# Weighted rows summed by accumulating transposes and in a PSUM bank, in a fused SSD and product-key expert kernel

## The chip, the cores and the metric

The kernel runs on one core of a Trainium2 chip. The metric is device time of one execution in microseconds, lower is better. The engines are PE (TensorE, matrix products), VectorE (DVE in the rows), ScalarE (ACT), POOL (GpSimd, which here only issues the gathers) and SP (loads and stores).

## What is computed

One layer over 4096 tokens of width 512, all in float32. First a state-space mixer (projection to 2320 columns, a causal convolution of four taps with silu, a chunked scan with 16 heads of 64 and a state of 128, a gate, an RMS norm, an output projection), a residual and a layer norm:

```python
x = _layernorm(x + _L0_attn_ref(x, ...), axis=-1)
x = _layernorm(x + _L0_ffn_ref(x, ...), axis=-1)
```

Then a product-key expert layer: 64 experts of 4096 are picked for each token (8 heads, 8 each), and each expert is one row of a table of 256 + 512 columns. The first 256 columns are multiplied with the token's vector h and summed, the product is scaled by a softmax weight and goes through silu, and the result weighs the other 512 columns:

```python
h = act(jnp.einsum('btd,cd->btc', hidden_states, W_up) + b_up)
h = jnp.einsum('btc,pc->btp', h, W_down) + b_down
...
de = down_embed[indices]
ue = up_embed[indices]
z = jnp.einsum('btd,bthkd->bthk', h, de)
z = act(z * jax.nn.softmax(sc, axis=-1))
out = jnp.einsum('bthk,bthkd->btd', z, ue)
```

## The kernel before

The tokens go in 32 tiles of 128, one token to a partition. Every engine has its instructions written out by hand in a fixed order, and semaphores tie the engines together. The function `tile(i, ...)` of each engine writes one iteration: the expert layer's front of tile i (x1 turned, up, down and key projections, top-k, expert numbers), the mixer of tile i+1, and between them the rows of the expert sum of tile i-1.

The 64 gathered rows of a tile pass through a ring of 13 slots in SBUF (`ring`, 768 columns a slot). POOL issues one indirect gather for each row, in order, and waits for the slot's former row to be released. The rows are cut into 22 groups by the table `GROUPS`; a letter says who weighs a row: P for PE, D for VectorE. Groups 0 to 3 are handled at the end of iteration i (`new`), groups 4 to 21 within iteration i+1 (`old`). For each row VectorE does a `dot` (L1034) with h, for each group a product with the softmax weights (`times_prob`, L1040). ScalarE takes the silu (`coefs`). A D row is then weighed and added by VectorE (`weigh`, L1053) into `total` in SBUF, one group later; the row is released by that. For a P row ScalarE writes a diagonal matrix of the coefficient (`diag_c`, three buffers, L583), and PE multiplies it with the row's 512 columns, accumulating in PSUM bank 5 (`weighted`, L457), which releases the row. At the end `back_sum` (L1085) adds bank and `total`, and the second layer norm follows (`back_norm`, `back_sqrt` on ScalarE).

The other steps that are spoken of, by PE's order in an iteration: `xbc_proj` (L307, input projection of the next tile, 80 matmul records in three parts), `turn_x1` (L404, four transposes), `up_proj` (L416, four parts), `down_proj` (L428), `turn_h`, `key_scores` (L445), `z_proj` (L314), `step_sums` (L325), `turn_x` (L333 and on), `y_off` (L351), `y_diag` (L367 and L370), `state_in` (L379), `turn_y` (L385), `out_proj` (L395). On ScalarE: `inputs` (L602, L605), `masked_steps` (L618), `conv_silu` (L610), `gates` (L628), `decays` (L633 to L642), `soft_exp` (L700), `end_decay`, `state_decay`, `save_x1` (L717). On VectorE: `convolve` (L866), the top-k steps (L946 to L1013), `masked_products` (L879, L882), the scan's sums (L891 to L904), `residual` and `norm1`. A float32 matmul shows as two records, a transpose as one.

## Time and profile before

| | |
|---|---|
| median of three runs | 3709.2 us (3702.64 to 3727.6) |
| profiled execution | 3701.2 us, span 3699.2 us |
| granted TensorE clock, mean | 0.892 |
| PE busy | 3142.5 us, 85% |
| VectorE busy | 2855.0 us, 77% |
| POOL busy | 2179.2 us, 59% |
| ScalarE busy | 1673.5 us, 45% |

Busy shares are averages over the span; the chain of work that ended last is followed back from the last instruction, at each step to what released it. Times in rows are microseconds from the span's start.

### The profile page before, as it was taken

To read this page: it belongs to the slowest core of one execution; us is meant where nothing else is said; L and a number is where in the kernel's file an instruction comes from. 1 tells how busy PE (TensorE), PEld (TensorE's weight loads), DVE (VectorE), ACT (ScalarE), POOL (GpSimd) and SP (SyncE) were. 2 spreads that over 40 slices of the span, in tenths; PEclk is the share of its full clock that TensorE was granted. 3 is DMA by queue.
4 is the path that set the end of the run, shared out by engine and by line. 5 is a ranking of instruction groups with operands and counts; after the bars stand their busy time and mean duration, and the time that the engine had idled before them with its cause. 6 is when DMAs were issued, how large, how long until landed. Compare 5 with 4: busy or idle time off the path is not lost.

```text
span 3699.2 us, 50404 instructions
## 1 busy us (share of the span) xinstructions
PE 3142.5 (85%) x13856; PEld 2095.6 (57%) x13856; DVE 2855.0 (77%) x10664; ACT 1673.5 (45%) x4833; POOL 2179.2 (59%) x2056
## 2 busy tenths in 40 slices
PE   8888899898888888888789889888888888888864
PEld 8665555565555656555556555556555555655531
DVE  1568788788878878888788788887888887888776
ACT  0545455345545435554444454444554543445421
POOL 0056566575665665666566666666566665666566
PEclk9988899898898998999898899898889998988875
DMA  6167677687776776777687777777777777777677
GB/s 212 50 215 239 222 243 240 225 260 226 233 253 221 240 249 224 241 237 250 203 260 230 230 243 244 225 252 240 227 236 255 245 236 237 238 235 237 219 243 251
DMA packets 189354, 857.11 MB, mean 232 GB/s; under 512 B 36176, under 2 KB 39376, under 8 KB 188048
## 3 DMA queue, kind: packets, MB, share of 16 engines
q0 software_dynamic: 163840, 805.44, 67.4%
q1 hardware_dynamic: 19104, 34.87, 2.8%
q10 hardware_dynamic: 6128, 13.60, 1.0%
q8 instruction: 109, 1.79, 0.2%
q14 instruction: 173, 1.42, 0.1%
HBM read 845.38 MB, written 8.39 MB: 231 GB/s over the span
## 4 chain that ended last, share of the span: by engine, by line
PE 42%; DVE 20%; issue 16%; ACT 9%; another core or an unknown queue 5%; DMA 4%; POOL 3%; DVEq 0%; ACTq 0%; POOLq 0%; SPq 0%
PE bank L416 10%; PE bank L457 10%; DVE acc L1053 5%; PE bank L307 5%; DVE ring L1034 4%; DMA ring<-embed,idx 4%; POOL ring L262 3%; PE bank L370 3%; PE bank L395 3%; PE bank L367 2%; PE bank L428 2%; DVE v L946 2%; PE bank L290 1%; PE bank L333 1%
## 5 line engine op out<-in xcount | busy, mean ns | idle before, releaser
L262 POOL DMA_INDIRECT ring<-embed,idx x2048 | 2177.9, 1063 | 1506.2 <-PE bank L457 627.3
L1053 DVE SCALAR_TENSOR_TENSOR acc<-ring,coef,acc 128x512 f32<-128x512 f32 x1248 | 933.0, 748 | 84.2 <-ACT coef L587 39.7
L457 PE MATMUL bank<-ring,diag_c 128*128 128x512 f32 x1536 | 867.6, 689 | 141.5 <-issue 76.7
L1034 DVE SCALAR_TENSOR_TENSOR ring<-ring,hcur 128x256 f32<-128x256 f32 x2048 | 826.7, 418 | 187.4 <-DMA ring<-embed,idx 162.9
L583 ACT ACTIVATE diag_c<-cst,zp 128x128 f32<-128x128 f32 x768 | 281.2, 400 | 995.8 <-DVE zp L1040 555.3
L416 PE MATMUL bank<-zs,w_up 128*128 128x128 f32 x4096 | 546.4, 293 | 113.2 <-ACT zs L685 67.7
L416 PEld LDWEIGHTS bank<-zs,w_up 128*128 128x128 f32 x4096 | 524.6, 207 | 181.1 <-issue 91.8
L457 PEld LDWEIGHTS bank<-ring,diag_c 128*128 128x128 f32 x1536 | 310.7, 220 | 504.0 <-issue 335.0
L866 DVE SCALAR_TENSOR_TENSOR xc<-raw,taps,xc 128x128 f32<-128x128 f32 x960 | 285.0, 345 | 136.0 <-ACT xc L605 132.7
L307 PE MATMUL bank<-ut,w_in 128*128 128x128 f32 x2560 | 341.6, 291 | 56.0 <-issue 54.2
L307 PEld LDWEIGHTS bank<-ut,w_in 128*128 128x128 f32 x2560 | 327.3, 206 | 84.8 <-issue 84.4
L587 ACT ACTIVATE coef<-zp 128x3 f32<-128x3 f32 (+3 forms) x576 | 114.9, 199 | 348.3 <-DVE zp L1040 202.9
L395 PE MATMUL bank<-w_out,xdec 128*128 128x512 f32 x512 | 232.3, 607 | 7.6 <-issue 5.5
L428 PE MATMUL bank<-w_down,seg 128*128 128x256 f32 x1024 | 229.4, 381 | 4.3 <-issue 4.3
L314 PE MATMUL bank<-w_in,ut 128*128 128x512 f32 x512 | 224.9, 592 | 0.0
L428 PEld LDWEIGHTS bank<-w_down,seg 128*128 128x128 f32 x1024 | 195.5, 192 | 50.1 <-issue 25.3
L325 PE MATMUL bank<-seg,cst 128*128 128x512 f32 x256 | 136.8, 659 | 99.4 <-ACT zs L628 79.2
L691 ACT ACTIVATE seg<-bank,bup 128x128 f32<-128x128 f32 x512 | 143.3, 368 | 96.7 <-remote 76.7
L1034 DVE DVE_READ_ACCUMULATOR ring<-ring,hcur 128x1 f32 x2048 | 165.4, 81 | 3.0 <-issue 2.9
L395 PEld LDWEIGHTS bank<-w_out,xdec 128*128 128x128 f32 x512 | 96.2, 193 | 124.8 <-issue 121.1
L314 PEld LDWEIGHTS bank<-w_in,ut 128*128 128x128 f32 x512 | 97.2, 190 | 122.0 <-issue 122.0
L618 ACT ACTIVATE seg<-cst,cur 128x128 f32<-128x128 f32 x512 | 158.2, 386 | 4.7 <-DVE cur L856 4.7
(132 smaller groups left out, 3646.5 us busy)
## 6 DMA issues: line engine op xcount, KB each, us to landing
ring<-embed,idx POOLq DMA_INDIRECT x2048
ring<-uT SPq DMA_DIRECT2D x4, 2048.0 KB, 9.6
ut<-uT SPq DMA_DIRECT2D x32, 256.0 KB
zs<-u SPq DMA_DIRECT2D x32, 256.0 KB
out<-acc SPq DMA_DIRECT2D x32, 256.0 KB
w_in<-W_in ACTq DMA_DIRECT2D x1, 4608.0 KB, 21.4
w_up<-W_upT ACTq DMA_DIRECT2D x1, 4096.0 KB, 19.2
w_out<-W_out ACTq DMA_DIRECT2D x1, 2048.0 KB, 9.6
```

Of the source, the lines that this page charges most:

```text
L262: pool.indirect_dma_start(out=ring[:, k % RING, :], out_offset=None, in_=embed, in_offset=bass.IndirectOffsetOnAxis(ap=idx[:, half, k:k + ...
L307: m = pe.matmul(bank[XBC_BANKS[part]][:, (c % 4) * P:(c % 4 + 1) * P], w_in[:, k, DI + c * P:DI + (c + 1) * P], uT_v[:, k, :], start=(k == ...
L314: m = pe.matmul(bank[Z_BANKS[b]][:, :], uT_v[:, k, :], w_in[:, k, b * BANK:(b + 1) * BANK], start=(k == 0), stop=(k == KD - 1))
L395: m = pe.matmul(bank[OP][:, :], yT[:, c * P:(c + 1) * P], w_out[:, c, :], start=(c == 0), stop=(c == KX - 1))
L416: m = pe.matmul(bank[UP_BANKS[b]][:, (c % 4) * P:(c % 4 + 1) * P], w_up[:, k, c * P:(c + 1) * P], x1T[:, k, :], start=(k == 0), stop=(k == ...
L428: m = pe.matmul(bank[DOWN][:, 0:DP], h1T[:, c, :], w_down[:, c, :], start=(c == 0), stop=(c == KU - 1))
L457: pe.matmul(bank[SUM][:, :], diag_c[:, n % DIAGS, :], ring[:, k % RING, DP:ROW], start=(n == 0), stop=(n == len(PE_ROWS) - 1)).then_inc(ro ...
L583: act.activation(diag_c[:, n % DIAGS, :], ident, ACT.Silu, scale=zp[:, k:k + 1]).then_inc(diag_ok, 1)
L618: m = act.activation(seg[:, hh, :], upto, ACT.Copy, scale=cur[:, 1, hh:hh + 1])
L866: dve.scalar_tensor_tensor(out=xc[:, c, :], in0=raw[:, c, j:j + P], scalar=taps[:, c, j:j + 1], in1=xc[:, c, :], op0=ALU.mult, op1=ALU.add ...
L1034: dve.scalar_tensor_tensor(out=ring[:, k % RING, 0:DP], in0=ring[:, k % RING, 0:DP], scalar=1.0, in1=hcur[:, :], op0=ALU.mult, op1=ALU.mul ...
L1053: dve.scalar_tensor_tensor(out=total, in0=ring[:, k % RING, DP:ROW], scalar=coef[:, k:k + 1], in1=x1[:, :] if n == 0 else total, op0=ALU.m ...
```

## The change

P rows: ScalarE takes the silu of the whole group, waits for it, and multiplies the 512 columns of each P row in the ring by their coefficient, in place. PE then transposes the scaled row in four pieces of 128 columns into bank 5, accumulating over the rows, so that the bank holds the transposed sum. `diag_c` is gone. When all P rows of a tile are in, ScalarE copies the bank to `obuf` (`keep_sum`), PE turns it back into the same bank (`turn_sum`), and VectorE's `back_sum` waits for that.

D rows: VectorE's running sum lies in PSUM bank 3 (`running`); the last D row of a tile writes `total` in SBUF. With bank 3 and bank 5 taken, all other stages are laid into the six others, and the waits that guard those banks change with them. The table of groups is another one: 33 P rows and 31 D rows a tile, for 24 and 40, and the steps between the groups stand in another order on PE, ScalarE and VectorE.

```diff
-DIAGS = 3
-GROUPS = ("DDD", "PPP", "DDD", "DDD", "PDD", "PP", "PDDD", "PDD", "DD", "PPD", "DDDD", "PDDD", "PPDD", "DD", "PDD", "PD", "PPPP", "P", "DDD", "PDD", "PPPD", "D")
+GROUPS = ("PP", "PPPD", "PPPD", "DD", "DD", "PPD", "PDDD", "DD", "DDD", "PPPD", "DDD", "PDDD", "PDD", "PPP", "PD", "PPP", "PPPP", "PP", "D", "PPDD", "PP", "DDD")
...
-        Z_BANKS, SEG_BANKS, XT_BANKS, MISC, YOFF_BANKS = (0, 2), (4, 1, 3, 0), (1, 3), 2, (4, 0)
-        Y_BANKS, ST_BANKS, YT_BANKS, OP, XBC_BANKS = (6, 7), (1, 3), (2, 4), 0, (6, 7, 1)
-        X1T, UP_BANKS, DOWN, HT, SIM_BANKS, SUM = 3, (2, 4, 0, 6), 7, 1, (6, 7), 5
+        Z_BANKS, SEG_BANKS, XT_BANKS, MISC, YOFF_BANKS = (0, 2), (4, 1, 0, 2), (4, 1), 0, (2, 0)
+        Y_BANKS, ST_BANKS, YT_BANKS, OP, XBC_BANKS = (6, 7), (4, 1), (2, 0), 6, (7, 2, 0)
+        X1T, UP_BANKS, DOWN, HT, SIM_BANKS, SUM = 6, (4, 1, 7, 2), 6, 6, (7, 6), 5
+        running = bank[3]
...
                 for k in rows_of(g, "P"):
                     n = PE_ROWS.index(k)
-                    pe.wait_ge(diag_ok, len(PE_ROWS) * t + n + 1)
+                    pe.wait_ge(scaled_ok, len(PE_ROWS) * t + n + 1)
                     if n == 0 and not first:
                         pe.wait_ge(sum_ok, 3 * t - 2)
-                    pe.matmul(bank[SUM][:, :], diag_c[:, n % DIAGS, :], ring[:, k % RING, DP:ROW],
-                              start=(n == 0), stop=(n == len(PE_ROWS) - 1)).then_inc(row_pe, 1)
+                    for c in range(KD):
+                        m = pe.matmul(bank[SUM][:, c * P:(c + 1) * P], ring[:, k % RING, DP + c * P:DP + (c + 1) * P],
+                                      ident, start=(n == 0 and c == 0), stop=(n == len(PE_ROWS) - 1),
+                                      is_transpose=True, skip_group_check=True)
+                    m.then_inc(row_pe, 1)
+
+            def turn_sum(t):
+                pe.wait_ge(sumT_ok, t + 1)
+                for c in range(KD):
+                    m = pe.transpose(bank[SUM][:, c * P:(c + 1) * P], obuf[:, c * P:(c + 1) * P], ident)
+                m.then_inc(back_mm, 1)
...
+                a, b = FIRST[g], FIRST[g + 1]
+                act.wait_ge(zp_ok, NGRP * t + g + 1)
+                act.activation(coef[:, a:b], zp[:, a:b], ACT.Silu).then_inc(coef_ok, 1)
+                mine = rows_of(g, "P")
                 if mine:
...
+                    act.wait_ge(coef_ok, NGRP * t + g + 1)
+                for k in mine:
+                    act.activation(ring[:, k % RING, DP:ROW], ring[:, k % RING, DP:ROW], ACT.Copy,
+                                   scale=coef[:, k:k + 1]).then_inc(scaled_ok, 1)
+
+            def keep_sum(t):
+                act.wait_ge(row_pe, len(PE_ROWS) * (t + 1))
+                act.wait_ge(out_done, 16 * t + 16)
+                act.activation(obuf, bank[SUM][:, :], ACT.Copy).then_inc(sumT_ok, 1)
...
-                dve.scalar_tensor_tensor(out=total, in0=ring[:, k % RING, DP:ROW], scalar=coef[:, k:k + 1],
-                                         in1=x1[:, :] if n == 0 else total,
+                dve.scalar_tensor_tensor(out=total if n == len(DVE_ROWS) - 1 else running[:, :],
+                                         in0=ring[:, k % RING, DP:ROW], scalar=coef[:, k:k + 1],
+                                         in1=x1[:, :] if n == 0 else running[:, :],
                                          op0=ALU.mult, op1=ALU.add).then_inc(row_used, 1)
...
             def back_sum(t):
                 dve.wait_ge(row_used, len(DVE_ROWS) * (t + 1))
-                dve.wait_ge(row_pe, len(PE_ROWS) * (t + 1))
+                dve.wait_ge(back_mm, t + 1)
```

PE, from the end of one iteration into the next, before: `turn_y`, `out_proj`, the rows of the new tile, `xbc_proj`, `turn_x1`, the rows of the old tile, `up_proj`. A count behind x is in instructions, a row's 128x512 product being one.

```order
L385 MATMUL bank<-cst,xdt 128x128 x8
L395 MATMUL bank<-w_out,xdec 128x512 x8
L457 MATMUL bank<-ring,diag_c 128x512 x3
L307 MATMUL bank<-ut,w_in 128x128 x40
L404 MATMUL bank<-cst,xdt 128x128 x4
L457 MATMUL bank<-ring,diag_c 128x512
L416 MATMUL bank<-zs,w_up 128x128 x16
L457 MATMUL bank<-ring,diag_c 128x512 x3
```

The same place in the changed kernel, where four transposes make a row and L465 is `turn_sum`:

```order
L388 MATMUL bank<-cst,xdt 128x128 x8
L398 MATMUL bank<-w_out,xdec 128x512 x8
L465 MATMUL bank<-cst,acc 128x128 x4
L457 MATMUL bank<-cst,ring 128x128 x32
L308 MATMUL bank<-ut,w_in 128x128 x40
L406 MATMUL bank<-cst,xdt 128x128 x4
L457 MATMUL bank<-cst,ring 128x128 x12
L420 MATMUL bank<-zs,w_up 128x128 x64
```

Eight rows of the new tile now stand ahead of the input projection, for three, and three rows of the old tile (groups 5 and 6) ahead of an up projection that is no longer divided.

ScalarE at the same place in the changed kernel, from the copies of yT (L676) to the coefficients of group 3; L591 scales a row, L597 is `keep_sum`, L685 and L713 the two square roots:

```order
L676 ACTIVATE xdec<-bank 128x512 x2
L681 ACTIVATE xdt,sm<-xdt 128x1024
L586 ACTIVATE coef<-zp 128x3
L586 ACTIVATE coef<-zp 128x2
L591 ACTIVATE ring<-ring,coef 128x512 x2
L597 ACTIVATE acc<-bank 128x512
L685 ACT_TABLE_LOAD
L685 ACTIVATE sm<-sm,epsc 128x1
L713 ACTIVATE smb<-mvb,epsc 128x1
L586 ACT_TABLE_LOAD
L586 ACTIVATE coef<-zp 128x4
L591 ACTIVATE ring<-ring,coef 128x512 x3
```

Before, ScalarE went from the copies of yT and the gated squares straight to the square roots, and then to the coefficients and the three diagonals of groups 0 to 2; now group 0 and `keep_sum` stand ahead of the square roots, and the six scalings of groups 1 and 2 follow the square root of the old tile (L713), which waits for `back_sum`.

ScalarE in the middle of an iteration, before, from the convolution's silu (L610) to the softmax's exponential (L700); L618 is the last masks, L628 the gates, L633 to L642 the exponentials and copies of `decays`, L583 the diagonals of groups 16 and 17:

```order
L610 ACTIVATE xc<-xc 128x1280
L618 ACTIVATE seg<-cst,cur 128x128 x4
L628 ACTIVATE zs<-bank 128x512 x2
L633 ACT_TABLE_LOAD
L633 ACTIVATE seg<-bank 128x512 x4
L636 ACTIVATE decay<-bank 128x16
L637 ACTIVATE decay<-bank 128x16
L638 ACTIVATE decay<-bank 128x16
L642 ACTIVATE bcb<-bank 128x256
L583 ACT_TABLE_LOAD
L583 ACTIVATE diag_c<-cst,zp 128x128 x4
L700 ACT_TABLE_LOAD
```

And in the changed kernel, where L619 is the convolution's silu, L627 the masks, L637 the gates and L709 the softmax's exponential, behind which `decays` follows:

```order
L619 ACTIVATE xc<-xc 128x1280
L586 ACTIVATE coef<-zp 128x3
L591 ACTIVATE ring<-ring,coef 128x512 x3
L627 ACTIVATE seg<-cst,cur 128x128 x12
L586 ACTIVATE coef<-zp 128x2
L591 ACTIVATE ring<-ring,coef 128x512
L627 ACTIVATE seg<-cst,cur 128x128 x4
L586 ACTIVATE coef<-zp 128x3
L591 ACTIVATE ring<-ring,coef 128x512 x3
L637 ACTIVATE zs<-bank 128x512 x2
L709 ACT_TABLE_LOAD
L709 ACTIVATE raised<-raised 128x64
```

The convolution's silu and all but four masks have moved ahead of groups 14 and 15, and the softmax's exponential ahead of `decays`, under one table load.

## Rows read from the trace of the kernel before

**Rows 1.** The page's first section: span, and busy time of each engine.
```profile
span 3699.2 us, 50404 instructions
PE 3142.5 (85%) x13856; PEld 2095.6 (57%) x13856; DVE 2855.0 (77%) x10664; ACT 1673.5 (45%) x4833; POOL 2179.2 (59%) x2056
```
**Rows 2.** The chain that ended last, by engine and by line.
```profile
PE 42%; DVE 20%; issue 16%; ACT 9%; another core or an unknown queue 5%; DMA 4%; POOL 3%; DVEq 0%; ACTq 0%; POOLq 0%; SPq 0%
PE bank L416 10%; PE bank L457 10%; DVE acc L1053 5%; PE bank L307 5%; DVE ring L1034 4%; DMA ring<-embed,idx 4%; POOL ring L262 3%; PE bank L370 3%; PE bank L395 3%; PE bank L367 2%; PE bank L428 2%; DVE v L946 2%; PE bank L290 1%; PE bank L333 1%
```
**Rows 3.** Line L404: count, ns min/median/max, first and last start in us.
```profile
L404 PE MATMUL bank<-cst,xdt x128: 272/273/476, 146.3 to 3521.7; 128*128 128x128 f32 x128
```
**Rows 4.** The chain in order of time: start us, us, what.
```profile
1440.08 4.55 another core or an unknown queue
...
1610.89 1.94 PE bank L333 x8
...
1624.17 0.86 PE bank L457 x2
...
1645.15 1.00 issue
...
1649.00 8.93 PE bank L307 x80
1657.93 0.44 PE bank L404 x4
```
**Rows 5.** Groups of instructions: count, busy us, mean ns, idle before and its releaser.
```profile
L262 POOL DMA_INDIRECT ring<-embed,idx x2048 | 2177.9, 1063 | 1506.2 <-PE bank L457 627.3
L1053 DVE SCALAR_TENSOR_TENSOR acc<-ring,coef,acc 128x512 f32<-128x512 f32 x1248 | 933.0, 748 | 84.2 <-ACT coef L587 39.7
L457 PE MATMUL bank<-ring,diag_c 128*128 128x512 f32 x1536 | 867.6, 689 | 141.5 <-issue 76.7
L1034 DVE SCALAR_TENSOR_TENSOR ring<-ring,hcur 128x256 f32<-128x256 f32 x2048 | 826.7, 418 | 187.4 <-DMA ring<-embed,idx 162.9
L583 ACT ACTIVATE diag_c<-cst,zp 128x128 f32<-128x128 f32 x768 | 281.2, 400 | 995.8 <-DVE zp L1040 555.3
L866 DVE SCALAR_TENSOR_TENSOR xc<-raw,taps,xc 128x128 f32<-128x128 f32 x960 | 285.0, 345 | 136.0 <-ACT xc L605 132.7
L587 ACT ACTIVATE coef<-zp 128x3 f32<-128x3 f32 (+3 forms) x576 | 114.9, 199 | 348.3 <-DVE zp L1040 202.9
```
**Rows 6.** Groups with shapes kept apart: same columns.
```profile
L700 ACT ACT_TABLE_LOAD x31 | 39.8, 1283 | 0.5
...
L921 DVE SCALAR_TENSOR_TENSOR xdt<-bank,sm,zs 128x512 f32<-128x512 f32 x32 | 24.0, 751 | 34.1 <-issue 21.9 <-DVE sm L917 6.0 <-PE bank L395 5.7
...
L717 ACT ACTIVATE x<-xdt 128x512 f32<-128x512 f32 x32 | 19.7, 615 | 0.0
```
**Rows 7.** VectorE in order of time: start us, us, line, operation.
```profile
1620.03 2.31 DVE L882 TENSOR_TENSOR seg<-seg,bcb 128x2048 f32<-128x2048 f32 x1
...
1637.82 0.68 DVE L1085 TENSOR_TENSOR acc<-acc,bank 128x512 f32<-128x512 f32 x1
...
1639.37 0.18 DVE L1090 BATCH_NORM_AGGREGATE mvb<-st6b 128x2 f32<-128x6 f32 x1
```
**Rows 8.** PE in order of time, with its idle time before and the releaser.
```profile
1607.92 1.12 PE L325 MATMUL bank<-seg,cst 128*128 128x512 f32 x2 [1.44 <-ACT seg L618]
```
**Rows 9.** Windows: length; busy (count) of PE, PEld, DVE, ACT, POOL; clock; DMA; GB/s.
```profile
336.60:3299.20 2962.60, 2566.37 (x11424) 1701.48 (x11423) 2387.43 (x8965) 1410.47 (x4077) 1840.29 (x1729) 0.90 0.74 237
...
1510.90:1520.90 10.00, 9.95 (x49) 9.98 (x49) 5.96 (x21) 6.17 (x26) 3.87 (x4) 0.52 0.54 160
1624.90:1630.00 5.10, 5.10 (x48) 5.10 (x46) 3.92 (x15) 5.10 (x23) 3.35 (x3) 1.00 0.75 222
```
**Rows 10.** Who waited for whom: us in total, times, longest us.
```profile
POOL ring L262 <- PE bank L457: 627.3, 211, 10.7
...
POOL ring L262 <- issue: 550.8, 1720, 2.0
```

More of the change, by code:

```diff
@@ L303, in xbc_proj @@
                         pe.wait_ge(y_ok, 2 * i)
-                        pe.wait_ge(st_ok, 2 * i - 1)
+                if part == 1 and not first:
+                    pe.wait_ge(yT_ok, 2 * i)
                 for c in range(4 * part, min(4 * part + 4, KC)):
@@ L495, in tile @@
                     z_proj(i + 1, 0)
+                old(14)
+                if ahead:
                     z_proj(i + 1, 1)
@@ L512, in tile @@
                     y_diag(i + 1, False, 1)
[L513 to L514 removed]
                     state_in(i + 1)
[L516 removed]
+                old(19, 20)
                 if ahead:
@@ L519, in tile @@
                     out_proj(i + 1, False, 0)
-                new(0)
-                if ahead:
                     out_proj(i + 1, False, 1)
-                new(1, 2, 3)
+                old(21)
+                if not first:
+                    turn_sum(i - 1)
+                new(0, 1, 2, 3)
             xbc_proj(0, True, 0)
@@ L748, in tile @@
                 turn_h(i)
+                if ahead:
+                    conv_silu(i + 1)
                 old(13)
@@ L770, in tile @@
                     state_decay(i + 1, range(NH // 2))
+                old(20)
+                if ahead:
                     state_decay(i + 1, range(NH // 2, NH))
-                old(20, 21)
                 hand_over(i, first)
@@ L776, in tile @@
                     gated_squares(i + 1)
+                old(21)
+                new(0)
+                if not first:
+                    keep_sum(i - 1)
+                if ahead:
                     gated_rms(i + 1)
@@ L1159, in tile @@
                     scan_add(i + 1, 0)
-                old(21)
-                if ahead:
                     scan_add(i + 1, 1)
@@ L1164, in tile @@
                     scan_gate(i + 1, 1)
+                softmax(i, first)
+                new(0)
                 if not first:
                     weigh_all(i - 1, NGRP - 1, False)
-                softmax(i, first)
-                if not first:
-                    back_sum(i - 1)
-                new(0)
-                if not first:
-                    back_norm(i - 1)
                 new(1)
@@ L1175, in tile @@
                     new_state(i + 1)
+                if not first:
+                    back_sum(i - 1)
+                    back_norm(i - 1)
                 new(2)
```

132 lines of the change are left out of this document (57 added, 75 removed).

## The prediction

> **What bounds the kernel now.** I read the page's busy shares first, then the chain of work that ended last, then the groups of instructions, then one tile in order of time. No engine is full: PE is busy 85% of the span, VectorE 77%, POOL 59%, ScalarE 45% [rows 1]. The chain says who is waited for: PE 42%, VectorE 20%, "issue" 16%, ScalarE 9%; by line the gathered rows weigh most, PE's weighted sum (L457) at 10% and VectorE's (L1053) at 5% [rows 2]. So the engines wait for each other in turn, and a microsecond taken from PE counts only in the stretches in which PE is last.
>
> The transposes of x1 (L404) stand once in a tile, from 146.3 to 3521.7 us [rows 3]: 31 periods of 108.9 us. I cut a period into four stretches by PE's order. **A** runs from L404 through the up, down and key projections. **B** goes on to the diagonal products of the scan (L367). **C** ends with the output projection (L395). **D** is the rest: the first rows of the new tile and the input projection (L307). The tile from 1554.5 to 1657.9 is the worked example.
>
> **Costs of the parts.** One weighted row on PE is two records of L457 and costs 0.86 us on the chain at the upper clock [rows 4]; over the run, 867.6 us of busy time for 768 rows are 1.13 us a row [rows 5]. Four transposes of 128x128 cost 0.44 us (L404 at 1657.93); eight cost 1.94 at the lower clock (L333 at 1610.89), 0.97 for four [rows 4]. So a transposed row costs 0.44 to 0.97. With the old mix of clocks I take 1.13 x 0.44/0.86 = 0.58. PE then pays 33 rows and one turn back, 34 x 0.58 = 19.7 us a tile, for 24 x 1.13 = 27.1: 7.4 less (12.1 less to 5.9 more at the ends).
>
> The Trainium skill's page "TensorE: Matmul & The Clock Gate" (Part 4) says that the full clock doesn't engage for transposes. By that, every row would cost 0.97, 5.9 us a tile more than before instead of 7.4 less. The trace disagrees in part: L404's four took 0.44, so behind matmuls transposes do run fast; whether they hold the clock up no row shows.
>
> VectorE loses 9 of 40 rows at 0.748 [rows 5], 6.7 us of busy time a tile. No row shows it writing PSUM. The same form reading PSUM (L921) takes 0.751 [rows 6], a plain sum reading it (L1085) 0.68 [rows 7]; I take 0.75, with 0.68 to 0.82 as bounds, 2 us a tile either way. VectorE's 23% of idle time [rows 1] hides most of this.
>
> ScalarE scales a 128x512 row for the first time. A copy of that shape takes 0.615 (L717) [rows 6], a diagonal took 0.400 [rows 5]. A tile has 33 x 0.615, 0.6 for the kept sum and 22 coefficient calls of 0.2, 25.3 in all, for 24 x 0.400 + 18 x 0.2 = 13.2. The softmax's exponential now stands beside the other exponentials, so two table loads of 1.28 [rows 6] go. Net 9.5 us more on 52.3 (1673.5/32): 62 of about 103, so ScalarE isn't the bound as a whole, but where PE stands waiting for a scaled row, each such row shows.
>
> The six banks cost nothing as I see it: each new wait is for a reader that PE's next step waits for anyway (yT's copies, the second Z gate, the taps). If one is late, it costs what a ScalarE copy costs, 0.6.
>
> **A: -5.1.** The order has 10 rows here before (11.3 us) and 8 now (4.6): 6.7 less. Against it, PE now waits for groups 5 and 6 ahead of the first up projection, and ScalarE turns x1T out only behind group 6. Counted from the end of the output projection, VectorE's old norm is done at 3.2 (see D); then come 15 dots of 0.418, 7 weighings of 0.748, four taps of 0.345 [rows 5] and some 2.7 of residual and norm: 19.2. Two coefficient calls' latencies, a scaling and the copy add 1.6: 20.8. L404 ends at 8.8 + 8.9 + 0.4 = 18.1 and its copy alone would take to 18.8. So a wait of 2.0, less 0.4 for work beside it: 1.6. The ends are -7.8 (8 rows at 0.44, no wait) and 0, if the wait grows beyond the 4.55 us that the chain lost at this place at 1440.08 [rows 4].
>
> **B: -4.0.** PE's rows grow from 7 to 13, 7.9 us against 7.5: nothing. What goes is waiting: the masks and the convolution's silu now stand ahead of groups 14 and 15 on ScalarE, where PE waited 1.44 us for a mask at 1607.92 [rows 8]; a table load goes too. VectorE's mask product (L882) ended at 1622.34 [rows 7] and PE came to L367 at 1625.03 [rows 4], 2.7 later. Two weighings fewer stand ahead of L882 (1.3). If PE now arrives first, the stretch ends with VectorE: 2.7 + 1.3. The bound on the other side is 0: six rows (groups 16 and 17) now need 6 x 0.615 = 3.7 us of ScalarE just ahead of L367.
>
> **C: -1.5.** Four rows before and four now, 2.2 us less on PE, part of it hidden by VectorE's gate. The far end is +3.4: the scan's 48 matmuls took 9.95 us at a granted clock of 0.52 and 5.10 at 1.00 [rows 9].
>
> **D: +5.0.** This is the price of the change. Before, the input projection began 3.85 us after the output projection (1645.15 to 1649.00) [rows 4]. Now eight rows of the new tile stand there, behind the turn back, and ScalarE scales groups 1 and 2 only after the old tile's deviation. The path: turn back 0.5; VectorE's sum and statistics 1.7 (1637.82 to 1639.55 [rows 7]); square root 0.3 (then VectorE's norm, 0.7); table load 1.28; two coefficient calls, each waited for, 0.8; six scalings 3.7; last row 0.44. That is 8.8 us, 5.0 more. Queued behind it on PE is the whole input projection, 8.93 us [rows 4], for which the next L404 waits; norm and state on VectorE are ready sooner and hide none of it. Its ends are +3.7 (scalings overlap by a third) and +7 (a gather or group 2 late).
>
> **Sum.** -5.1 - 4.0 - 1.5 + 5.0 = -5.6 us a tile, 31 times: -174 us. The tail, after the last L404, is paced row by row by gather, coefficient and release; I leave it as it is, with 2 us more for the sum's way back. The profiled execution took 3701.2 us with a span of 3699.2, so the sum gives 3529. The median of the runs, 3709.2, is 8 above that execution; I put 3535.
>
> **The rivals.**
> *No change (0.14).* The time that PE gives up turns into waiting. For it: POOL needs 64 x (1.063 + 0.32 of issue) = 88.5 us a tile [rows 5, 10], and waited 627.3 us, 19.6 a tile, for PE to release ring slots [rows 10]; together 108. If the longer way of a PE row (coefficient, scaling, four transposes) keeps that wait, the period stays, and the time is 3670 to 3740. Against it: the slots of group 5 are now released before the up projection, not behind its first quarter.
>
> *Slower (0.14).* PE's clock. In the steady stretch of 27 tiles PE was busy 2566.4 of 2962.6 us at 0.90 granted [rows 9], 95.1 of 109.7 a tile, 85.5 at full clock. With 20.6 of old rows out (24 x 0.86) and 15.0 of transposes in (34 x 0.44) it is 79.9. With the same 14.6 of idle time the period is equal again when the granted clock falls to 79.9/95.1 = 0.84. At 0.80 a period is 114.5, the run about 3850. For it: the waits in D, and the sparse rows ahead of L367, leave PE partly idle just before the scan, which was already seen at 0.52. Against it: the long matmul runs of A don't depend on the rows. The skill's rule on transposes, above, would lead here.
>
> *More (0.10).* PE arrives early everywhere, stalls like that at 1440.08 fall beside other work, and A gives 7.8, B 6, C 2.2, while D costs 3.7: -12.3 a tile, 3320; most of this case lies above 3400.
>
> *That the change doesn't do what it says*, a VectorE that is slower into PSUM, costs 2 us a tile, mostly off the chain, and is inside the forecast's range.
>
> **How the numbers follow.** Forecast 0.62, more 0.10, no change 0.14, slower 0.14. About 1% is what a measurement of this kernel can tell from no change. So faster 0.72, same 0.14, slower 0.14. The forecast's own range is 3430 to 3670, from -8.8 to -1.1 a tile: A at -7.8 with D at +4.5 on one side, D at +7 with A at -2.6 on the other. For 8 in 10 it reaches into the no-change case: 3425 to 3715.
>
> **What would show it.** Right: a period of L404's successor near 103; about 0.58 us a row on PE; an input projection that begins 8 to 9 us behind the output projection, with PE waiting there for ScalarE's scaled ring rows; the scan's products waiting for VectorE's mask product; two table loads fewer a tile. Wrong: PE's granted clock under 0.84; POOL's wait for PE still at 20 us a tile; VectorE's PSUM rows over 0.82; up projections that wait over 4 us for x1T.

## The result and the profile after

The changed kernel takes 3993.8 us (median of 10 runs, 3964.1 to 4016.9) where the kernel before takes 3710.9 in the same session: a ratio of 1.0745, with an interval of 1.0705 to 1.0785. It is 7% slower; forecast were 3535 us and a range of 3425 to 3715.

The page of the changed kernel, its busy shares, granted clock and chain (they answer to [rows 1, 2]; L406, L420, L308, L398 and L1072 are the lines that were L404, L416, L307, L395 and VectorE's L1053):

```profile
PE 3173.8 (79%) x16672; PEld 2473.6 (62%) x16672; DVE 2683.2 (67%) x10376; ACT 2081.2 (52%) x5222; POOL 2048.9 (51%) x2056
PEclk9888888888889888788888888888888888888875
PE 44%; DVE 23%; issue 15%; another core or an unknown queue 8%; ACT 5%; DMA 4%; POOL 1%; DVEq 0%; POOLq 0%; ACTq 0%; SPq 0%
```

PE, VectorE and POOL are busy for a smaller share than before (79, 67 and 51%, from 85, 77 and 59%): they wait more. ScalarE, which scales the rows now, is busier (52%, from 45). The groups say where the waiting is (they answer to [rows 5, 10]):

```profile
L262 POOL DMA_INDIRECT ring<-embed,idx x2048 | 2047.6, 1000 | 1950.3 <-PE bank L457 1078.5
L457 PE MATMUL bank<-cst,ring 128*128 128x128 f32 x4224 | 647.5, 306 | 219.3 <-ACT ring L591 106.4
L1072 DVE SCALAR_TENSOR_TENSOR bank<-ring,coef,bank 128x512 f32<-128x512 f32 x928 | 697.4, 752 | 320.5 <-ACT coef L586 222.9
L591 ACT ACTIVATE ring<-ring,coef 128x512 f32<-128x512 f32 x1056 | 699.5, 714 | 16.0 <-ACT coef L586 0.5
L420 PE MATMUL bank<-zs,w_up 128*128 128x128 f32 x4096 | 598.3, 305 | 163.9 <-issue 161.5
L308 PE MATMUL bank<-ut,w_in 128*128 128x128 f32 x2560 | 415.8, 317 | 173.1 <-issue 170.8
L700 ACT ACTIVATE seg<-bank,bup 128x128 f32<-128x128 f32 x512 | 145.4, 366 | 517.3 <-remote 399.0
```

Two numbers are new. PE sat idle for 332 us under "issue", waiting for nothing that the profile shows, between the short matmuls of the up and the input projection (97 us before). Busy and idle together these two lines (L420, L308) take 1351 us, 294 more than before; the whole span grew by 313. And POOL waited 1078.5 us for PE to give back ring slots (627.3 before). One tile shows both (timelines of PE, ScalarE and POOL; `...` stands for lines left out):

```profile
1652.19 4.83 PE L457 MATMUL bank<-cst,ring 128*128 128x128 f32 x24 [2.50 <-ACT ring L591]
1656.86 3.74 PE L308 MATMUL bank<-ut,w_in 128*128 128x128 f32 x32
...
1662.18 0.41 PE L308 MATMUL bank<-ut,w_in 128*128 128x128 f32 x2 [1.14 <-issue]
1663.63 0.37 PE L308 MATMUL bank<-ut,w_in 128*128 128x128 f32 x1 [1.04 <-issue]
1664.34 0.37 PE L308 MATMUL bank<-ut,w_in 128*128 128x128 f32 x1 [0.34 <-issue]
1665.74 0.37 PE L308 MATMUL bank<-ut,w_in 128*128 128x128 f32 x1 [1.03 <-issue]
...
1672.07 6.67 PE L308 MATMUL bank<-ut,w_in 128*128 128x128 f32 x36 [0.33 <-issue]
...
1680.32 7.67 PE L420 MATMUL bank<-zs,w_up 128*128 128x128 f32 x64
...
1705.15 1.47 PE L457 MATMUL bank<-cst,ring 128*128 128x128 f32 x12
...
1672.33 0.60 ACT L611 ACTIVATE raw<-bank 128x512 f32<-128x512 f32 x1 [11.35 <-remote]
...
1668.75 0.95 POOL L262 DMA_INDIRECT ring<-embed,idx  x1 [0.30 <-issue]
1680.42 0.94 POOL L262 DMA_INDIRECT ring<-embed,idx  x1 [10.73 <-PE bank L457]
...
1695.09 0.94 POOL L262 DMA_INDIRECT ring<-embed,idx  x1 [0.30 <-issue]
1706.57 0.94 POOL L262 DMA_INDIRECT ring<-embed,idx  x1 [10.54 <-PE bank L457]
```

PE issues 32 matmuls of the input projection in 3.7 us, then 12 in 11 us, one to three at a time, 0.7 or 1.4 us apart, then 36 in 6.7. ScalarE's copy of the first part (those first 32) begins 11.7 us after the last of them has ended. Meanwhile POOL issues gather upon gather, 1.25 us apart, until no slot is free, and then waits 10.7 us, since PE takes no row while it projects. The same happens again in the up projection. I call steps of 0.35 to 3 us between the starts of neighbouring matmuls of these two lines *slow steps*; less 0.11 each they come to 236 + 229 us of the run, against 84 + 68 before.

ScalarE's late copy is no single case. A wait whose end the profile ties to no instruction is called "remote"; these are the largest of the changed kernel, for ScalarE's copies of the two projections and VectorE's top-k behind the key scores (total, times, longest):

```profile
ACT seg L700 <- remote: 399.0, 52, 13.8
ACT raw L611 <- remote: 287.0, 34, 13.9
DVE v L965 <- remote: 158.1, 37, 8.7
```

In the kernel before the same three came to 76.7, 100.7 and 70.3 us. All three wait for a semaphore that PE raises behind a matmul.

By the four stretches of the prediction (means of 24 tiles, us from the first transpose of x1):

| | before | after | change | predicted |
|---|---|---|---|---|
| A, to the end of the key scores | 43.2 | 42.1 | -1.1 | -5.1 |
| B, to the first diagonal product | 30.2 | 26.8 | -3.4 | -4.0 |
| C, to the end of the output projection | 20.4 | 21.8 | +1.4 | -1.5 |
| D, to the next tile | 15.8 | 29.4 | +13.6 | +5.0 |
| period | 109.6 | 120.1 | +10.5 | -5.6 |

In D the input projection begins 10.7 us behind the output projection (forecast 8.8) and then takes 18.9 us, not the 8.93 of one tile.

### The profile page after: what moved, and what is told of

It is laid out like the page before. It is cut to its first block, busy times and chain, and to the rows that moved or that the text cites. A ratio compares the mean times of both kernels' runs of the same rounds, so it can differ in the third digit from the quotient of the medians.

```text
span 4011.9 us, 55310 instructions
## 1 busy us (share of the span) xinstructions
PE 3173.8 (79%) x16672; PEld 2473.6 (62%) x16672; DVE 2683.2 (67%) x10376; ACT 2081.2 (52%) x5222; POOL 2048.9 (51%) x2056
## 4 chain that ended last, share of the span: by engine, by line
PE 44%; DVE 23%; issue 15%; another core or an unknown queue 8%; ACT 5%; DMA 4%; POOL 1%; DVEq 0%; POOLq 0%; ACTq 0%; SPq 0%
PE bank L420 12%; PE bank L308 8%; PE bank L457 6%; DVE ring L1053 5%; DMA ring<-embed,idx 4%; PE bank L398 3%; PE bank L373 3%; PE bank L430 3%; DVE bank L1072 2%; DVE i L972 2%; PE bank L370 2%; DVE v L965 2%; PE bank L382 1%; PE bank L290 1%
## 5 line engine op out<-in xcount | busy, mean ns | idle before, releaser
L262 POOL DMA_INDIRECT ring<-embed,idx x2048 | 2047.6, 1000 | 1950.3 <-PE bank L457 1078.5
L1072 DVE SCALAR_TENSOR_TENSOR bank<-ring,coef,bank 128x512 f32<-128x512 f32 x928 | 697.4, 752 | 320.5 <-ACT coef L586 222.9
L1053 DVE SCALAR_TENSOR_TENSOR ring<-ring,hcur 128x256 f32<-128x256 f32 x2048 | 821.1, 419 | 125.8 <-DMA ring<-embed,idx 99.9
L457 PE MATMUL bank<-cst,ring 128*128 128x128 f32 x4224 | 647.5, 306 | 219.3 <-ACT ring L591 106.4
L457 PEld LDWEIGHTS bank<-cst,ring 128*128 128x128 f32 x4224 | 552.9, 159 | 356.8 <-issue 178.9
L420 PE MATMUL bank<-zs,w_up 128*128 128x128 f32 x4096 | 598.3, 305 | 163.9 <-issue 161.5
L591 ACT ACTIVATE ring<-ring,coef 128x512 f32<-128x512 f32 x1056 | 699.5, 714 | 16.0 <-ACT coef L586 0.5
L420 PEld LDWEIGHTS bank<-zs,w_up 128*128 128x128 f32 x4096 | 558.7, 218 | 200.8 <-issue 200.0
L308 PE MATMUL bank<-ut,w_in 128*128 128x128 f32 x2560 | 415.8, 317 | 173.1 <-issue 170.8
L308 PEld LDWEIGHTS bank<-ut,w_in 128*128 128x128 f32 x2560 | 380.9, 228 | 204.9 <-issue 204.4
L700 ACT ACTIVATE seg<-bank,bup 128x128 f32<-128x128 f32 x512 | 145.4, 366 | 517.3 <-remote 399.0
L586 ACT ACTIVATE coef<-zp 128x2 f32<-128x2 f32 (+3 forms) x704 | 140.3, 204 | 503.3 <-DVE zp L1059 346.3
L398 PE MATMUL bank<-w_out,xdec 128*128 128x512 f32 x512 | 238.8, 621 | 10.0 <-ACT xdec L676 9.1
L965 DVE MAX8 v<-bank 128x8 f32<-128x64 f32 x512 | 72.8, 214 | 202.5 <-remote 158.1
L373 PE MATMUL bank<-xdt,seg 128*128 128x64 f32 x1024 | 192.4, 326 | 0.0
L373 PEld LDWEIGHTS bank<-xdt,seg 128*128 128x128 f32 x1024 | 190.1, 260 | 0.0
## 6 DMA issues: line engine op xcount, KB each, us to landing
w_up<-W_upT ACTq DMA_DIRECT2D x1, 4096.0 KB, 18.8
```

Of the source, the lines that this page charges most:

```text
L262: pool.indirect_dma_start(out=ring[:, k % RING, :], out_offset=None, in_=embed, in_offset=bass.IndirectOffsetOnAxis(ap=idx[:, half, k:k + ...
L308: m = pe.matmul(bank[XBC_BANKS[part]][:, (c % 4) * P:(c % 4 + 1) * P], w_in[:, k, DI + c * P:DI + (c + 1) * P], uT_v[:, k, :], start=(k == ...
L373: m = pe.matmul(at[:, col + hh % 2 * HD:col + hh % 2 * HD + HD], seg[:, hh, :], xdt[:, hh * HD:(hh + 1) * HD], start=False, stop=(c % 4 == ...
L398: m = pe.matmul(bank[OP][:, :], yT[:, c * P:(c + 1) * P], w_out[:, c, :], start=(c == 0), stop=(c == KX - 1))
L420: m = pe.matmul(bank[UP_BANKS[b]][:, (c % 4) * P:(c % 4 + 1) * P], w_up[:, k, c * P:(c + 1) * P], x1T[:, k, :], start=(k == 0), stop=(k == ...
L457: m = pe.matmul(bank[SUM][:, c * P:(c + 1) * P], ring[:, k % RING, DP + c * P:DP + (c + 1) * P], ident, start=(n == 0 and c == 0), stop=(n ...
```

## The experiments

Ratios are to the runs of the kernel before in the same session (their medians were 3712, 3727, 3786, 3794 and 3732, so times from different sessions are compared by these ratios alone). "Slow steps" are those of the input and of the up projection; POOL's wait is its time between gathers beyond 0.3 us each, per tile. A blank stands where the number plays no part. The kernels are described below the table, in groups by question; their edits are shown shortened.

| kernel | us | ratio [interval] | slow steps | POOL's wait |
|---|---|---|---|---|
| before | 3709 | 1 | 84 + 68 | 21.7 |
| after | 3994 | 1.075 [1.071, 1.079] | 236 + 229 | 36.5 |
| after_light | 3965 | 1.067 [1.061, 1.074] | 214 + 233 | |
| before_light | 3723 | 1.002 [0.999, 1.006] | 40 + 67 | |
| after_long | 3621 | 0.976 [0.968, 0.983] | | 23.3 |
| before_long | 3464 | 0.930 [0.925, 0.936] | | 13.5 |
| after_diag | 3959 | 1.070 [1.062, 1.077] | 237 + 223 | 33.2 |
| after_hold | 4642 | 1.243 [1.235, 1.250] | 0 + 0 | |
| after_newlate | 3998 | 1.072 [1.066, 1.078] | 21 + 310 | 35.8 |
| after_div | 4065 | 1.087 [1.080, 1.094] | 244 + 263 | 38.1 |
| before_undiv | 3918 | 1.051 [1.045, 1.056] | 21 + 10 | 29.2 |
| after_plain | 3009 | 0.794 [0.792, 0.797] | 0 + 0 | |
| after_plain_paced | 3044 | 0.802 [0.793, 0.811] | 0 + 0 | |
| before_plain | 3037 | 0.801 [0.792, 0.809] | 0 + 0 | |
| after_table | 4139 | 1.091 [1.081, 1.101] | 73 + 111 | 41.4 |
| after_mix | 3882 | 1.024 [1.021, 1.027] | 143 + 122 | 31.9 |
| after_mix_div | 4056 | 1.072 [1.069, 1.076] | 157 + 283 | 37.0 |
| before_turn | 3752 | 0.988 [0.983, 0.993] | 54 + 107 | 24.3 |
| before_turn_mix | 3670 | 0.970 [0.961, 0.980] | 61 + 150 | 20.5 |
| before_mix | 3599 | 0.963 [0.959, 0.968] | | |

### What makes PE issue slowly?

**Fewer bytes per gather** (after_light, before_light):

```
-  out=ring[:, k % RING, :], in_=embed
+  out=ring[:, k % RING, 0:DP], in_=embed.rearrange("n (a c) -> (n a) c", c=DP)
```

> The changed kernel, but each gather fetches 256 of a row's 768 columns (a third of the bytes; the upper part of each slot is filled once, and the fetched rows are other rows of the table). All instructions of PE, VectorE, ScalarE and POOL stay. Theory S (PE is handed its instructions slowly while the gathers fill the DMA queues, and the dense streams of 128-column matmuls, L308 and L420, feel it): the steps of 0.35 us and more between neighbouring matmuls of these lines, which cost 466 us of the run in the changed kernel and 151 in the one before, go to under 50, and the time falls from 3994 to 3400 to 3650. Theory C (transposes, or the idle time around them, cost PE its clock) and theory W (the waits of the new rows for ScalarE and later releases): the rows land sooner, which is worth little; 3850 to 3990, slow steps as before.

> The kernel before, with the same lighter gathers. Theory S: its 151 us of slow steps go, 3500 to 3620. If S is the whole reason that the change did not gain, the changed kernel with light gathers stands below this one, by 100 to 200 us. C and W: 3650 to 3710, and the changed kernel with light gathers stays 200 or more above it.

Missed by every form of S. The gathers moved 268.6 MB where they had moved 805.4, and in the changed kernel the two lines wait under "issue" as they did. Groups of after_light:

```profile
L423 PE MATMUL bank<-zs,w_up 128*128 128x128 f32 x4096 | 603.2, 306 | 164.9 <-issue 162.3
L311 PE MATMUL bank<-ut,w_in 128*128 128x128 f32 x2560 | 409.1, 315 | 153.6 <-issue 151.4
```

The bytes are not the cause. (In before_light the slow steps of the input projection fell from 84 to 40 us, with no gain in time.)

**Fewer instructions for the same columns** (after_long, before_long): the two projections as 512-column matmuls. What lands in the banks is then not turned, so these two kernels compute something else.

```
-  matmul(bank[..][:, (c % 4) * P:(c % 4 + 1) * P], w_up[:, k, c * P:(c + 1) * P], x1T[:, k, :])
+  matmul(bank[..][:, :], x1T[:, k, :], w_up[:, k, b * BANK:(b + 1) * BANK])
```

> The changed kernel, but the input projection and the up projection are issued as matmuls of 512 columns (the operands exchanged, so what lands in the banks is not turned): the same columns streamed, a quarter of the instructions, gathers untouched. Theory S in the form that it is the supply of instructions: slow steps gone, 3500 to 3680. S in the form that the gathers' traffic slows PE's own reading or writing, and C and W: PE streams as many columns beside the same gathers, so over 3850.

> The kernel before with the input projection and the up projection issued as 512-column matmuls (what lands in the banks is not turned). The changed kernel had gained 372 us from this edit and stood at 0.976 of the kernel before. If the slow issue of short matmuls is what the change lost by, the kernel before gains only 100 to 170 from it (its slow steps were 151 us), to 3540 to 3620 where the kernel before takes 3712, so 0.955 to 0.975, and the two kernels then stand within 2% of each other. If the change still wins as predicted where issue is not slow, this kernel stands at 0.99 or more.

Groups of after_long, the same two projections:

```profile
L418 PE MATMUL bank<-w_up,zs 128*128 128x512 f32 x1024 | 507.1, 658 | 79.6 <-ACT zs L692 78.9
L308 PE MATMUL bank<-w_in,ut 128*128 128x512 f32 (+1 forms) x768 | 286.2, 529 | 0.5 <-issue 0.5
```

No wait under "issue" is left, beside the same gathers. The changed kernel gains 9.9 points. But the kernel before gains 7.0, more than forecast: with long matmuls the change still loses, 0.976 to 0.930. So the slow issue is only part of its loss. The granted clock differs in this pair too, 0.884 to 0.930.

**No gathers beside the two projections** (after_hold):

```
+  if k == RING and t < NT - 2: pool.wait_ge(xbc_mm, 3 * t + 9)
+  if k == 21 and t < NT - 1: pool.wait_ge(h1_mm, 4 * t + 8)
```

> The changed kernel; POOL waits at the gather of row 13 of a tile until the next input projection is done, and at row 21 until the up projection is done, so that no gather is issued beside the two dense streams. Nothing else changes. Lighter gathers had left the slow steps as they were, longer matmuls took them away. Theory Sg (gathers in flight, whatever their bytes, slow PE's issue of dense short matmuls): the slow steps of the two lines go from 466 us to under 80; the rows come later by some us, and the time is 3600 to 3800. Theory Si (PE's dense stream alone outruns its supply of instructions, whatever POOL does): slow steps stay near 466 and the time rises to 4000 to 4200.

Groups of after_hold:

```profile
L426 PE MATMUL bank<-zs,w_up 128*128 128x128 f32 x4096 | 519.4, 295 | 0.7 <-issue 0.7
L314 PE MATMUL bank<-ut,w_in 128*128 128x128 f32 x2560 | 297.2, 278 | 0.6 <-issue 0.6
L1059 DVE SCALAR_TENSOR_TENSOR ring<-ring,hcur 128x256 f32<-128x256 f32 x2048 | 828.1, 421 | 1218.9 <-DMA ring<-embed,idx 1197.4
```

Not one slow step is left: Si falls. The time rises all the same, since VectorE's dots now wait 1197 us for rows, a price that I had put far too low. The supply of rows is as tight as PE.

**Plain transfers in place of gathers** (after_plain, after_plain_paced, before_plain), the second with a fill of POOL ahead of each:

```
-  pool.indirect_dma_start(out=ring[:, k % RING, :], in_=embed, in_offset=..idx[:, half, k:k + 1]..)
+  pool.dma_start(ring[:, k % RING, :], embed[k % 32 * P:(k % 32 + 1) * P, :])
```

> The changed kernel, but each gather is a plain transfer of 128 consecutive rows of the table into the same slot, so many bytes as before, with no list of indices (the rows are others than the picked ones). Without gathers beside the streams the slow steps had gone to 0, with a third of the bytes they had stayed. Theory Sd (it is the making and handling of the gathers' own descriptors that slows PE's issue): slow steps under 60 us, time 3350 to 3650. Theory Sq (any transfer into the ring at that pace does it): slow steps 300 or more, time 3850 to 4000.

> The changed kernel with plain transfers, and a fill on POOL ahead of each, so that two transfers stand about 1.2 us apart as two gathers did (POOL needs 0.54 for a plain transfer, 1.0 for a gather). If the slow issue came from the gathers themselves, it stays away (slow steps under 40 us) and the time lies at 3200 to 3500; if what the plain transfers took away was only the scarcity of rows, the time is back at 3850 to 4000.

> The kernel before with plain transfers of 128 consecutive rows in place of the gathers, as the changed kernel had them when it ran in 3009 us without one slow step. If the slow issue beside gathers is what turned the change's gain into a loss, this kernel stands above 3009: by 174 us if the prediction's terms hold, so at 3100 to 3250. If the change loses by its own order and waits too, it stands below 3009.

Groups of after_plain_paced:

```profile
L266 POOL MEMSET pace<- 128x800 uint8 x2048 | 1603.5, 783 | 484.3 <-PE bank L460 299.0
L267 POOL DMA_DIRECT2D ring<-embed x2048 | 1102.1, 538 | 11.9 <-issue 9.1
L423 PE MATMUL bank<-zs,w_up 128*128 128x128 f32 x4096 | 465.8, 276 | 0.7 <-issue 0.7
L311 PE MATMUL bank<-ut,w_in 128*128 128x128 f32 x2560 | 293.4, 276 | 0.5 <-issue 0.5
```

With as many bytes and packets, and with one transfer in 1.23 us as before, the slow issue is gone: Sd holds, Sq and scarcity fall. The times of all three lie below what I had expected, and more goes than the slow steps: none of the three has a single "remote" wait left. So it is the gathers beside which PE issues slowly and its releases come late. By which way, no run here shows: a gather differs from a plain transfer in how POOL makes it and in the scattered rows that it reads, and these runs don't part the two. It is not that gathers land later: from issue to the end of the last packet a gather takes 4.3 us in the median in the changed kernel, a plain transfer 4.1 in after_plain_paced. Nor are there more loads of instructions: 131 packets of 16 KB on queue q8 in the changed kernel, in after_plain and in after_hold. Without gathers the change is worth almost nothing: 3009 to 3037.

### Clock, transposes, scaling

**The rows by diagonals again** (after_diag):

```
-  act.activation(ring[:, k % RING, DP:ROW], ring[:, k % RING, DP:ROW], ACT.Copy, scale=coef[:, k:k + 1])
+  act.activation(diag_c[:, n % DIAGS, :], ident, ACT.Copy, scale=coef[:, k:k + 1])
-  four matmuls(bank[SUM][:, c * P:..], ring[..], ident, is_transpose=True)
+  matmul(bank[SUM][:, :], diag_c[:, n % DIAGS, :], ring[:, k % RING, DP:ROW])
```

> The changed kernel with one part undone: PE's 33 rows are weighted by a diagonal of ScalarE in one 512-column matmul each, as before the change, with no way back for the sum; table of groups, order, banks and VectorE's rows in PSUM stay. Theory C: the granted clock returns to 0.88 or more and the time to 3600 to 3750. S: PE's rows now issue half the instructions, so the input projection is caught less (half of its lost 236 us), the undivided up projection as before: 3800 to 3930. W (ScalarE's scaling): the new rows come sooner by 2 to 3 us a tile, 3900.

The cores' view of after_diag:

```profile
core 0: 3952.4 us, clock 0.914
```

The granted clock rises from 0.851 to 0.914, above the 0.892 of the kernel before, and the time falls by 0.9% only. So C falls as the whole account: the transposes, with what they do to the clock, are not what the change lost by. It doesn't price the clock alone, since PE's rows cost more by diagonals (after_diag; in the changed kernel L457, busy and idle, took 302 us less):

```profile
L458 PE MATMUL bank<-ring,diag_c 128*128 128x512 f32 x2112 | 1005.2, 612 | 163.2 <-issue 91.8 <-ACT diag_c L590 56.8 <-DVE acc L1099 14.3
```

About as much was won elsewhere, part of it by the clock: the scan's 48 matmuls take 5.5 us in each of 24 tiles of after_diag. In the changed kernel they take 5.5 in ten of them and 8.9 to 10.5 in fourteen, 8.1 in the mean, and in the kernel before 9.8 to 10.1 in two, 5.9 in the mean. Two tiles of the changed kernel (windows as in [rows 9], the clock third from the end; 1.00 and 0.50 are the two levels, 2.4 and 1.2 GHz):

```profile
1268.30:1273.70 5.40, 5.40 (x50) 5.40 (x50) 4.35 (x18) 5.37 (x21) 4.18 (x5) 1.00 0.76 236
1622.90:1633.30 10.40, 10.40 (x49) 10.40 (x50) 5.44 (x24) 8.43 (x29) 4.53 (x5) 0.50 0.59 191
```

Just ahead of the second PE had waited 1.86 us for VectorE's mask product, ahead of the first not at all.

**The transposes alone, in the kernel before** (before_turn): its `coefs` and `weighted` as in the change, with `keep_sum` and `turn_sum` added.

> The kernel before with one part of the change alone: PE's 24 rows are scaled by ScalarE and summed by accumulating transposes, the sum turned back; its table, order, banks and VectorE's rows in SBUF stay. By the prediction's terms PE has 13 us of busy time a tile less and the time falls to 3550 to 3680. By S PE issues 96 more short instructions a tile and the two lines' slow steps rise from 151 us towards 300: 3720 to 3850. By C the granted clock falls from 0.89 to 0.85 and the time rises likewise, with slow steps as before.

1.2% faster, with the granted clock at 0.864, from 0.886 (medians of the session). The transposes themselves are a small gain, less than my terms gave, and PE's loss of clock didn't undo it. So the loss lies in what came with them: the table, the order, the banks, VectorE's sum in PSUM. The last two were not tried alone; in the plain pair above the whole change, both included, loses nothing.

### Order and table

**One edit of order in the kernel before** (before_undiv):

```
-  old(4); up_proj 0; old(5, 6); up_proj 1; old(7); up_proj 2; up_proj 3; old(8, 9)
+  old(4, 5, 6); up_proj 0; up_proj 1; up_proj 2; up_proj 3; old(7, 8, 9)
```

> The kernel before with one edit of the change: groups 5 and 6 stand ahead of the whole up projection and group 7 behind it, so that its 128 short matmuls are one stream. Rows are still weighted by 512-column matmuls. Si and Sg: the slow steps of the up projection go from 68 us to 150 to 230, and the time rises by 80 to 170, to 3790 to 3880. C and W: 3690 to 3740.

The loss came, 5.1%, and not by slow steps, of which there are fewer than in the kernel before. Its rows, and the timelines of PE and POOL in one of its tiles:

```profile
L457 PE MATMUL bank<-ring,diag_c 128*128 128x512 f32 x1536 | 977.1, 770 | 341.1 <-ACT diag_c L581 252.0 <-issue 89.1
1639.54 5.49 PE L457 MATMUL bank<-ring,diag_c 128*128 128x512 f32 x6 [6.26 <-ACT diag_c L581]
1644.82 14.71 PE L416 MATMUL bank<-zs,w_up 128*128 128x128 f32 x128
1659.36 2.74 PE L457 MATMUL bank<-ring,diag_c 128*128 128x512 f32 x6
1661.20 0.94 POOL L262 DMA_INDIRECT ring<-embed,idx  x1 [9.53 <-PE bank L457]
```

PE first waits 6.3 us for rows to arrive, then projects for 14.7 us and takes none, while POOL waits 9.5 us for slots. Over the run PE's waits for rows grow from 141.5 to 341.1 us [rows 5], nearly all of the 211 us by which the span grows. Divided, the projection had covered the rows' way, and the rows had kept the slots moving.

**Rows of the new tile behind the input projection** (after_newlate): `new(1, 2, 3)` moves behind `xbc_proj`.

> The changed kernel; PE takes the new tile's rows of groups 1 to 3 behind the input projection, not ahead of it. So PE doesn't wait there for ScalarE (4.3 us a tile), the input projection no longer stands behind 24 transposes, and the slots of these rows are released later. Theory W (the waits of the new rows are the loss): 3840 to 3900, slow steps as before. Sg: the burst of gathers moves behind the input projection, its slow steps (236 us) go, those of the up projection grow: 3750 to 3880. Si: the input projection's slow steps halve, the up projection's grow by as much, since the transposes now stand ahead of it: 3850 to 3950.

**The up projection divided** (after_div): the edit of before_undiv, the other way round.

> The changed kernel; the up projection is divided on PE as before the change, with groups 5 and 6 behind its first quarter and group 7 behind the second; they are transposes still. The time to wait for a scaled row breaks the dense stream, the instructions stay as many. Si and Sg: the up projection's slow steps (229 us) fall to 100 to 150: 3860 to 3950. C and W: within 1% of the changed kernel's 3994.

Both times missed. In after_newlate the gathers' burst moves and the slow steps go along with it, from the input projection (236 to 21) to the up projection (229 to 310). In after_div nothing is won: in the new table groups 3 and 4 hold no row for PE, so the first quarter now stands right behind the input projection, and the longest stretch in which PE takes no row is 25.2 us a tile (23.5 in the changed kernel).

**The old table in the changed kernel** (after_table): only `GROUPS` is that of before.

> The changed kernel with the table of groups of the kernel before (24 rows for PE, three of them among the new tile's first twelve, not 33 and eight); order, banks, transposes and VectorE's sum in PSUM stay. Transposes alone, in the order and the table of before, had made the kernel before 1% faster, so what lost lies in table, order or banks. If it is the eight new rows ahead of the input projection, 3750 to 3850; if it is the order (undivided up projection behind groups 5 and 6, which cost the kernel before 5% by itself), 3880 to 4000.

Slower still, and missed both ways, with 40% of the slow steps and the longest wait of POOL in the table. Table and order hang together; this run does not part them.

**Part of the input projection in the wait of D** (after_mix, after_mix_div, before_turn_mix, before_mix): `xbc_proj` part 0 ahead of `new(1, 2, 3)`, parts 1 and 2 behind; in the two kernels on before the wait for `st_ok` moves to part 2, whose bank needs it.

> The changed kernel; PE takes the first part of the input projection ahead of the new tile's groups 1 to 3, in the time in which it waited for their scaled rows, and the other parts behind them. Theory W+S: the 4.3 us of waiting in D are filled, a third of the dense stream lies ahead of the burst of gathers; the input projection ends 8 to 12 us sooner after the output projection, part of it (5 or so) given back as a wait for groups 4 to 6 ahead of the up projection: 3780 to 3900. Theory R (the supply of rows through the 13 slots sets the period, slow steps or not): what is won in D is waited for ahead of the up projection, 3960 to 4020.

> As the last, and the up projection is divided again: groups 5 and 6 behind its first quarter, group 7 behind the second, with ScalarE's copy of x1T ahead of group 5. W+S and R both say that the rows of groups 5 and 6 then have the first quarter's time to arrive: 3600 to 3800 by W+S, 3850 to 3950 by R.

> A version meant to beat both: the kernel before with the transposes alone, and the first part of the input projection ahead of the new tile's rows, in the time in which PE waits for them. In the same place the changed kernel won 3%. If rows arrive in time for it: 0.96 to 0.975 of the kernel before; if the supply of rows takes it back ahead of the up projection: 0.98 to 0.995.

> The kernel before with the moved part of the input projection alone, rows weighted by 512-column matmuls as before; with the transposes it stood at 0.970. PE waits 3.9 us between the output and the input projection there. If the gain is the filled wait: 0.97 to 0.985; if it needs the transposes, which turned back cost 2.7 us in that place: 0.99 to 1.005.

PE's timeline of before_turn_mix, D of one tile:

```profile
1635.34 2.73 PE L308 MATMUL bank<-ut,w_in 128*128 128x128 f32 x23
1641.70 2.61 PE L459 MATMUL bank<-cst,ring 128*128 128x128 f32 x12
1644.14 5.52 PE L308 MATMUL bank<-ut,w_in 128*128 128x128 f32 x48
1649.50 0.60 PE L405 MATMUL bank<-cst,xdt 128*128 128x128 f32 x4
```

The wait is filled. after_mix loses 2.4% where the changed kernel lost 7.5; before_turn_mix and before_mix **beat both kernels**, by 3.0 and 3.7% against the kernel before. No gain of the transposes on top of it is shown: the two intervals overlap, and the version without them has the lower median. after_mix_div missed.

## Why the prediction was wrong

**D, +5.0, is the step that failed most.** It came to +13.6. It priced the wait ahead of the input projection (8.8 us; 10.7 measured) and took the projection behind it at its undisturbed 8.93. The kernel before took 12.3 on average there, which one window on a single tile had hidden, and the changed kernel takes 18.9: of the 13.6 us that D grew by, 7.0 are the later start and 6.6 the projection. In the tile shown, eight rows give back their slots from 1648.6 to 1657.0, right ahead of it, gathers stand beside most of the projection, and PE issues slowly.

**A, -5.1, failed by the same cause.** Its rows cost 4.8 us for 10.4, so 5.6 less (forecast 6.7), and no wait for x1T over 4 us came: the up projection begins 2.7 us into the tile, not 4.4. But undivided it takes 23.8 us, 5.1 of them under "issue", where the same 128 matmuls take 14.6 in before_undiv, almost without slow steps. I had priced this edit by the rows' cost on PE alone; before_undiv shows that it costs the kernel before 5.1% by itself, there by PE's wait for rows ahead of the projection, which the changed kernel doesn't have at this place. The 4.55 us at 1440.08 [rows 4], the end of A's range, were a sign that I passed over: PE's transposes of x1 had ended at 1439.4, and ScalarE's copy, which waits for them, began at 1444.65, a late release. (A slip besides: A's terms for VectorE add up to 18.8, not 19.2, which makes A -5.5.)

**The terms where gathers don't disturb.** With plain transfers the same stretches change by -4.2, -1.1, -1.5 and +6.1, where I had -5.1, -4.0, -1.5 and +5.0. So A, C and D were sized fairly as PE's own work; B was not, since with rows at hand the kernel before has little waiting there to lose (22.6 us, 30.2 with gathers). Even then the sum is -0.7, not -5.6. In the changed kernel itself B gave -3.4, near its term, y_diag waits 1.6 us for VectorE's mask product as foreseen, and a tile has two table loads fewer (196 table loads in the whole run, from 255). C, at +1.4, missed mostly by the clock, which I had named as its far end: the scan takes 2.2 us more in the mean, and with the diagonals of after_diag, at the full clock, C is 19.2, 1.3 less than before.

**The rivals.** "No change" named POOL's wait for PE's releases. I set it aside because group 5's slots come free ahead of the up projection. They do, and 12 gathers later the ring is dry: its 13 slots last 16 us at 1.25, and PE takes no row for 19.3 us around the input projection and 23.5 around the up projection. The wait grew from 21.7 to 36.5 us a tile, which is the 10.5 of the period and what POOL's faster gathers saved (below). But that is bookkeeping, a period being 64 gathers and POOL's waits, and doesn't show that the ring sets the pace: VectorE's dots waited 99.9 us for rows in the changed kernel, less than the 162.9 before [rows 5]. That PE's releases come late because PE issues slowly fits as well. "Slower" named the clock. It did fall, to 0.851, and cost C its gain; but after_diag has 0.914 and is nearly as slow, so the clock is not the main cause. The Trainium skill's rule ("TensorE: Matmul & The Clock Gate", Part 4), that the full clock doesn't engage for transposes, agrees in direction: with the transposes alone (before_turn) the granted clock went from 0.886 to 0.864. The time did not follow it.

**Sizes.** A transposed row cost 647.5 / 1056 = 0.61 us (0.58 forecast), a row summed in PSUM 0.752 (0.75), ScalarE's scaling 0.714 in the mean of its records (0.615). The prices of single instructions held; what they stood beside did not.

**What stays open.** How much of the loss is slow issue and how much the order: with long matmuls in both kernels the change still costs 4.9% (0.976 / 0.930), so about a third of the loss goes with the short matmuls, while on PE's own account the two projections hold 294 of the 313 us. They feed each other, and the shares are not additive. The clock's share is not parted either. And why a gather slows PE's issue and holds back its releases.

## What to carry to other kernels

Where slots of a ring are given back by an engine that also runs long stretches of other work, keep the releases spread through those stretches: here 13 slots last 13 x 1.25 = 16 us, and the changed kernel has stretches of 23.5 without one. To stay within that is not enough, as before_undiv does (14.5) and loses 5.1%: look too at which work covers the rows' way. Fill a wait for rows with the first part of the next projection, which won 3.7% here. Price a stretch by its mean over tiles and not by one clean tile, and read "issue" gaps inside a stream of short matmuls as a cost that moves with the gathers beside it. When a change bundles an operation with a new table and order, cost each alone: here the operation won 1%, and one edit of order by itself cost 5%.

## What the hardware showed unexpectedly

- Beside indexed gathers PE issued 128-column matmuls 0.7 or 1.4 us apart instead of 0.11, and PE's release of ScalarE's copy came 11.7 us late in the tile shown. A third of the bytes changed little; 512-column matmuls, plain transfers of the same bytes, or no gathers in flight took the slow issue away. Only the plain transfers took away every "remote" wait.
- A gather holds POOL for 1.00 us, a plain transfer for 0.54. Plain transfers in place of gathers took the kernel before from 3794 to 3037 us in one session.
- POOL's gather took 1.063 us before and 1.000 after, 130 us of POOL's time over 2048 gathers. It was 1.054 to 1.075 in every kernel here in which VectorE sums its rows in SBUF, and 0.990 to 1.011 in every one that sums in PSUM. The Trainium skill ("SBUF — State Buffer", Who interferes with whom) says that a VectorE instruction with two SBUF inputs contends with a GpSimd instruction that reads SBUF, and one with at most one SBUF input, outside the 2-port modes, does not; these runs agree in direction, as the dots, with two inputs in SBUF, stay in all of them.
